# A decoder layer over 16 sequences: the last down products in parts, five norms applied on another engine, a split moved, fillers ahead of two transpositions, and a new order of steps

### What does this kernel compute?

```python
x = _layernorm(x + _L0_attn_ref(x, L0_attn_w_qkv, L0_attn_w_o))          # softmax(q k^T / 16, causal) v, then @ w_o
x = _layernorm(x + _L0_xattn_ref(x, ctx_1024, ctx_1024, ...))            # softmax(q k^T / 4) v, then @ Wo.T + bo
x = _layernorm(x + _L0_ffn_ref(x, w_gate, w_up, w_down))                 # (silu(x wg^T) * (x wu^T)) wd^T

def _layernorm(x, axis=-1, eps=1e-05):
    m = jnp.mean(x, axis=axis, keepdims=True)
    v = jnp.var(x, axis=axis, keepdims=True)
    return (x - m) / jnp.sqrt(v + eps)
```

### What does the change do?

For sequences 14 and 15 the down step becomes three part steps of 8 matmuls, one for each third of the hidden width; they accumulate in the bank pair that scores or logits used, and the last one announces its two halves of the tokens one by one. The last third of the hidden width of sequence 15 is split by ScalarE and VectorE (the step "low") in place of GpSimd. Five of the 48 norms (the self norms of sequences 1 and 15, the cross norm of 15, the last norms of 14 and 15) are applied by VectorE, half by half, and the last norms of 14 and 15 are stored half by half. The other 43 norms stay on GpSimd, but multiply by the reciprocal deviation and add a shift, for which two more small operations are made. Eight matmuls of 512 columns whose result is overwritten stand ahead of the x1 transpositions of sequences 1 and 15. Besides, many places of steps and the delays by engine (LATER) are changed; these tables are shown in part.

```diff
 FILLERS = {-0.35: 10, 10.05: 4, 11.05: 4, 12.05: 4, 13.05: 4}
+
+TAIL = (SEQS - 2, SEQS - 1)
+LOWS = ((SEQS - 1, KK - 1),)
+APPLIED = (("s", 1), ("s", SEQS - 1), ("c", SEQS - 1), ("y", SEQS - 2), ("y", SEQS - 1))
+FILLED = {("transpose", "x1", 1, 0): 8, ("transpose", "x1", SEQS - 1, 0): 8}
...
 PLACES = {
...
-    ("norm", "c"): ("c", 22.6), ("transpose", "x2"): ("c", 26.4), ("gate", "", 0): ("c", 28.6), ("up", "", 0): ("c", 30.5),
-    ("gate", "", 1): ("c", 30.95), ("up", "", 1): ("c", 31.4), ("gate", "", 2): ("c", 32.8), ("up", "", 2): ("c", 32.8), ("down", ""): ("c", 35.9),
-    ("norm", "y"): ("c", 36.4),
+    ("norm", "c"): ("c", 22.4), ("transpose", "x2"): ("c", 26.5), ("gate", "", 0): ("c", 28.6), ("up", "", 0): ("c", 30.5),
+    ("gate", "", 1): ("c", 30.75), ("up", "", 1): ("c", 31.4), ("gate", "", 2): ("c", 32.8), ("up", "", 2): ("c", 32.8), ("down", ""): ("c", 35.9),
+    ("norm", "y"): ("c", 36.4), ("low", "", 2): ("c", 25.9), ("part", "", 0): ("c", 32.9), ("part", "", 1): ("c", 27.9),
+    ("part", "", 2): ("c", 31.9), ("apply", "s"): ("s", 21.4), ("apply", "c"): ("c", 24.9), ("apply", "y"): ("c", 34.9),
...
 ELSEWHERE = {
...
+    ("low", "", 2): {0: 27.4, 1: 26.8, 3: 28.9, 12: 27.9, 14: 27.4, 15: 26.9}, ("part", "", 0): {14: 30.4, 15: 27.0},
+    ("part", "", 1): {1: 29.9, 2: 30.9, 14: 30.55, 15: 27.1}, ("part", "", 2): {0: 31.7, 2: 31.8, 3: 31.7, 14: 30.6, 15: 27.2},
...
-LATER = {"act": {}, "dve": {"transpose": 0.62, "project": 0.62, "gate": 0.62, "up": 0.62, "value": 0.52, "maxima": 0.1}, "pool": {"up": 0.2, "split": 0.3, "transpose": 0.2}, "sp": {}}
+LATER = {"act": {}, "dve": {"transpose": 0.62, "project": 0.62, "gate": 0.62, "up": 0.62, "value": 0.62, "maxima": 0.1}, "pool": {"transpose": 0.3, "up": 0.3, "split": 0.3}, "sp": {}}
...
                 if (kind, what) == ("norm", "y"):
-                    sp.wait_ge(sem["normed"], AFTER[step, "normed"])
-                    sp.dma_start(token_rows(out, n), rows[n % ROWS][:]).then_inc(sem[f"stored{n % ROWS}"], 16)
+                    if (what, n) in APPLIED:
+                        for m in range(TT):
+                            sp.wait_ge(sem["applied"], AFTER[("apply", what, n, 0), "applied"] - TT + 1 + m)
+                            sp.dma_start(token_rows(out, n)[:, m, :], rows[n % ROWS][:, m, :]).then_inc(sem[f"stored{n % ROWS}"], 16)
+                    else:
+                        sp.wait_ge(sem["normed"], AFTER[step, "normed"])
+                        sp.dma_start(token_rows(out, n), rows[n % ROWS][:]).then_inc(sem[f"stored{n % ROWS}"], 16)
             for b in range(ROWS):
...
+                for _ in range(FILLED.get(step, 0)):
+                    nc.tensor.matmul(bank, w_hi[:, 0, 0, 0:P], w_hi2[:, 0:2 * SEQ], start=True, stop=True)
                 if kind == "transpose":
-                    pe.wait_ge(sem["normed"], AFTER[("norm", {"x1": "s", "x2": "c"}[what], n, 0), "normed"])
+                    ready, value = normal({"x1": "s", "x2": "c"}[what], n)
+                    pe.wait_ge(sem[ready], value)
...
+                if kind == "part":
+                    if i == 0:
+                        user = [s for s in EXPS if SIDE[s] == TAIL_SIDE[n]][-1]
+                        pe.wait_ge(sem["exps"], AFTER[user, "exps"])
+                    ready, value = rounded(n, i)
+                    pe.wait_ge(sem[ready], value)
+                    for m in range(TT):
+                        tok = slice(m * P, (m + 1) * P)
+                        for k in (2 * i, 2 * i + 1):
+                            for part in (h_hi, h_lo):
+                                last = nc.tensor.matmul(sides[TAIL_SIDE[n]][:, m, 0:D], part[:, k, tok], down_w[:, k, :],
+                                                        start=(k == 0 and part is h_hi), stop=(k == HK - 1 and part is h_lo))
+                        if i == KK - 1 or m == TT - 1:
+                            last.then_inc(sem["parts"], 1)
...
+                if kind == "low":
+                    act.wait_ge(sem["drained"], AFTER[("up", "", n, i), "drained"])
+                    act.wait_ge(sem["parts"], AFTER[("part", "", n - 1, i), "parts"])
+                    mine = hidden[GATE_AT["gate", "", n, i] % 2]
+                    nc.scalar.activation(h_hi[:, 2 * i:2 * i + 2, :], mine[:], ACT.Identity).then_inc(sem["high"], 1)
...
-                        freed = ("up",) + GATES[at - 2][1:]
-                        dve.wait_ge(sem["hidden"], AFTER[freed, "hidden"])
+                        freed, value = rounded(*GATES[at - 2][2:])
+                        dve.wait_ge(sem[freed], value)
...
+                if kind == "low":
+                    mine = hidden[GATE_AT["gate", "", n, i] % 2]
+                    hi, lo = (t[:, 2 * i:2 * i + 2, :] for t in (h_hi, h_lo))
+                    dve.wait_ge(sem["high"], AFTER[step, "high"])
+                    nc.vector.tensor_tensor(lo, mine[:], hi.bitcast(f32), ALU.subtract).then_inc(sem["hidden_late"], 1)
+                if kind == "apply":
+                    mine, mo = rows[n % ROWS], moments[what]
+                    dve.wait_ge(sem["normed"], AFTER[("norm", what, n, 0), "normed"])
+                    for m in range(TT):
+                        nc.vector.tensor_scalar(mine[:, m, :], mine[:, m, :], mo[:, m, 0:1], rstd[:, m:m + 1],
+                                                ALU.subtract, ALU.mult).then_inc(sem["applied"], 1)
+                if kind == "norm" and what == "y" and n in TAIL:
+                    mine = rows[n % ROWS]
+                    for m in range(TT):
+                        dve.wait_ge(sem["parts"], AFTER[("part", "", n, KK - 1), "parts"] - TT + 1 + m)
+                        settle(nc.vector.scalar_tensor_tensor(out=mine[:, m, :], in0=sides[TAIL_SIDE[n]][:, m, 0:D], scalar=0.5 * QSCALE ** 3,
+                                                              in1=mine[:, m, :], op0=ALU.mult, op1=ALU.add))
+                        settle(nc.vector.bn_stats(bn[:, m, :], mine[:, m, :]))
+                    nc.vector.bn_aggr(moments[what][:, 0, :], bn[:, 0, :])
+                    nc.vector.bn_aggr(moments[what][:, 1, :], bn[:, 1, :]).then_inc(sem["stats"], 1)
+                elif kind == "norm":
                     added = ("down", "", n, 0) if what == "y" else ("output", what, n, 0)
...
-                if kind == "up":
+                if kind == "up" and (n, i) not in LOWS:
                     gate = ("gate",) + step[1:]
                     mine = flat(hidden[GATE_AT[gate] % 2])
...
-                    if n:
+                    if n - 1 in TAIL:
+                        pool.wait_ge(sem["parts"], AFTER[("part", "", n - 1, i), "parts"])
+                    elif n:
                         down = ("down", "", n - 1, 0)
...
                 if kind == "norm":
                     mine, mo = rows[n % ROWS], moments[what]
                     pool.wait_ge(sem["stats"], AFTER[step, "stats"])
+                    earlier = NORMS[NORMS.index(step) - 1]
+                    if NORMS.index(step) and earlier[1:3] in APPLIED:
+                        name, value = normal(earlier[1], earlier[2])
+                        pool.wait_ge(sem[name], value)
+                    if (what, n) in APPLIED:
+                        settle(nc.gpsimd.tensor_scalar(ve[:], mo[:, :, 1], EPS, None, ALU.add))
+                        nc.gpsimd.tensor_tensor(rstd[:], ve[:], half[:], ALU.pow).then_inc(sem["normed"], 1)
+                        continue
+                    nc.gpsimd.tensor_scalar(minus[:], mo[:, :, 0], -1.0, None, ALU.mult)
                     settle(nc.gpsimd.tensor_scalar(ve[:], mo[:, :, 1], EPS, None, ALU.add))
                     settle(nc.gpsimd.tensor_tensor(rstd[:], ve[:], half[:], ALU.pow))
+                    settle(nc.gpsimd.tensor_tensor(shift[:], minus[:], rstd[:], ALU.mult))
                     for m in range(TT):
-                        last = nc.gpsimd.tensor_scalar(mine[:, m, :], mine[:, m, :], mo[:, m, 0:1], rstd[:, m:m + 1], ALU.subtract, ALU.mult)
+                        last = nc.gpsimd.tensor_scalar(mine[:, m, :], mine[:, m, :], rstd[:, m:m + 1], shift[:, m:m + 1], ALU.mult, ALU.add)
                     last.then_inc(sem["normed"], 1)
                 if (kind, what) == ("transpose", "x1"):
                     mine = rows[n % ROWS]

```

More of the change, by code:

```diff
@@ L53, with stands @@
     ("normalise", "c", 0): ("c", 19.5), ("normalise", "c", 1): ("c", 20.51), ("turn", "c"): ("c", 21.4), ("output", "c"): ("c", 22.4),
[3 rows of a table removed]
[4 rows of a table added]
 }
 ELSEWHERE = {
[5 rows of a table removed]
[L65 to L68, removed]
[4 rows of a table removed]
-}
-LATER = {"act": {}, "dve": {"transpose": 0.62, "project": 0.62, "gate": 0.62, "up": 0.62, "value": 0.52, "maxima": 0.1}, "pool": {"up": 0.2, "split": 0.3, "transpose": 0.2}, "sp": {}}
[6 rows of a table added]
+    ("gate", "", 1): {0: 28.75, 1: 30.65, 2: 30.95, 12: 30.85, 13: 29.7, 14: 28.7, 15: 25.75},
```

(52 more changed lines are left out.)

### What does the profiler show before the change?

The page is one execution under the profiler, slowest core; times in us unless marked ns, Lnnn a source line. Parts: engine busy times, 40 slices in busy tenths (PEclk is TensorE's granted clock), DMA queues, the critical chain, the costliest instruction groups (busy, mean ns, idle before and its releaser), DMA issues.

```text
span 892.1 us, 19002 instructions
## 1 busy us (share of the span) xinstructions
PE 781.0 (88%) x7674; PEld 626.6 (70%) x7674; DVE 569.2 (64%) x933; ACT 404.3 (45%) x617; POOL 425.7 (48%) x524
## 2 busy tenths in 40 slices
PE   5779668899998989999999999999989989779874
PEld 5556456677786777777777778777868777556664
DVE  1526246667777777777786767777766678475452
ACT  2224422554545545454555554555534454355320
POOL 3413542136455463636373745556462647214564
PEclk9779768999999999999999999999988999799997
DMA  8975537755746475765747475746466362350000
GB/s 186 149 135 96 71 54 98 101 90 81 108 68 109 60 109 77 107 84 90 103 69 106 67 108 75 113 64 111 62 94 85 54 115 37 65 56 3 13 13 25
DMA packets 72871, 73.80 MB, mean 83 GB/s; under 512 B 8208, under 2 KB 66384, under 8 KB 72784
## 3 DMA queue, kind: packets, MB, share of 16 engines
q1 hardware_dynamic: 71920, 71.53, 52.8%
q10 hardware_dynamic: 864, 1.05, 0.5%
HBM read 17.43 MB, written 4.19 MB: 24 GB/s over the span
## 4 chain that ended last, share of the span: by engine, by line
PE 65%; DVE 17%; POOL 8%; issue 3%; ACT 2%; DMA 2%; SPq 2%; POOLq 0%; DVEq 0%
PE general L409 17%; DVE row_max L697 10%; PE general L565 9%; PE summed L518 8%; PE general L575 6%; PE score L473 4%; PE logit L500 4%; PE score L486 4%; POOL rows L812 4%; PE score L475 4%; PE general L534 3%; PE score L477 2%; DMA stack_ks<-p_lo 2%; POOL probs L794 1%; DVE p_lo L680 1%
## 5 line engine op out<-in xcount | busy, mean ns | idle before, releaser
L697 DVE TENSOR_REDUCE row_max<-score 128x4 f32<-128x1024 f32 (+1 forms) x251 | 274.1, 1092 | 148.5 <-PE score L486 93.9
L635 ACT ACTIVATE probs<-logit 128x768 f32<-128x768 f32 (+1 forms) x250 | 228.9, 916 | 178.9 <-PE logit L500 177.1
L794 POOL TENSOR_SCALAR_AFFINE_SELECT probs<-probs 128x512 f32<-128x512 f32 x128 | 81.2, 640 | 142.9 <-ACT probs L635 142.6
L565 PE MATMUL general<-t_hi_x,gate_up 128*128 128x256 f32 x384 | 97.2, 292 | 2.4 <-DVE t_lo_x L671 2.1
L565 PE MATMUL general<-t_lo_x,gate_up 128*128 128x256 f32 x384 | 92.8, 281 | 0.0
L628 ACT COPY o_un<-summed 128x256 f32<-128x256 f32 x128 | 47.7, 373 | 76.2 <-PE summed L518 74.8
L565 PEld LDWEIGHTS general<-t_hi_x,gate_up 128*128 128x128 f32 x384 | 73.4, 191 | 4.3 <-DVE t_lo_x L671 2.3
L809 POOL TENSOR_SCALAR ve<-moments_s 128x2 f32<-128x2 f32 x16 | 3.8, 235 | 152.2 <-DVE moments_s L751 152.2
L565 PEld LDWEIGHTS general<-t_lo_x,gate_up 128*128 128x128 f32 x384 | 73.6, 192 | 0.0
L409 PE MATMUL general<-t_hi_x,w_hi 128*128 128x256 f32 x192 | 60.9, 317 | 13.1 <-POOL t_lo_x L779 11.7
L473 PE MATMUL score<-stack_kc,stack_qc 48*128 48x256 f32 x448 | 57.8, 337 | 12.8 <-DVE row_max L697 9.3
(11 more groups left out here) (130 smaller groups left out, 1966.6 us busy)
## 6 DMA issues: line engine op xcount, KB each, us to landing
stack_qs<-p_hi SPq DMA_DIRECT2D x66, 128.0 KB, 4.2
stack_ks<-p_hi SPq DMA_DIRECT2D x66, 128.0 KB, 4.2
stack_qc<-p_hi SPq DMA_DIRECT2D x60, 128.0 KB, 4.2
stack_kc<-p_hi SPq DMA_DIRECT2D x60, 128.0 KB, 4.1
stack_qs<-p_lo SPq DMA_DIRECT2D x34, 128.0 KB, 5.2
stack_ks<-p_lo SPq DMA_DIRECT2D x34, 128.0 KB, 5.3
landed_ctx<-ctxt_dram SPq DMA_DIRECT2D x16, 256.0 KB, 4.5
rows<-x_dram SPq DMA_DIRECT2D x16, 256.0 KB, 5.3
```

The costliest lines, as they stand in the source:

```text
L565: last = nc.tensor.matmul(two(bank)[:, c, :], gate_up[:, int(kind == "up"), k, h * P:(h + 1) * P], part[:, k, :], start=(k == 0 and part i ...
L635: nc.scalar.activation(probs[:, PAIR_AT[step], :, 0:width], sides[SIDE[step]][:, :, 0:width], ACT.Exp, scale=CROSS_SCALE if what == "c" el ...
L697: nc.vector.tensor_reduce(dst, src, AX, ALU.max, negate=True).then_inc(sem["row_max"], 1)
L794: nc.gpsimd.affine_select(out=blocks, in_=blocks, compare_op=ALU.is_ge, fill=0.0, base=0, pattern=[[0, 2], [0, 2], [1, P]], channel_multip ...
```

### What were the times without the change?

| | |
|---|---|
| time, median of 3 runs (lowest, highest) | 892.62 us (890.35, 896.49) |
| the profiled execution, its span | 893.86 us, 892.1 us |
| TensorE busy | 781.0 us, 88% |
| VectorE busy | 569.2 us, 64% |
| ScalarE busy | 404.3 us, 45% |
| GpSimd busy | 425.7 us, 48% |
| 50 to 110 us: TensorE busy, granted clock | 48.46 us, 0.81 |
| 110 to 170 us: TensorE busy, granted clock | 47.10 us, 0.79 |
| 240 to 600 us: TensorE busy, granted clock | 341.06 us, 1.00 |
| 870 to 893 us: TensorE busy, granted clock | 10.61 us, 0.72 |

### What was predicted before the run?

TensorE was taken to set the time in the middle, a chain of waits through several engines at the ends. Gains of 10.6 us, less 2 for longer norms, plus 1 for fillers, made 9.6 us: 883 us, 8 in 10 between 875 and 891.

### What happened to the run time?

New time over old: 0.9602, so faster.

| | before | after |
|---|---|---|
| time, median (lowest, highest) | 891.54 us (890.35, 896.49) | 857.96 us (852.33, 859.65) |
| ratio to before, 95% interval | 1 | 0.9602 (0.9542, 0.9662) |
| the profiled execution, its span | 893.86 us, 892.1 us | 852.33 us, 850.6 us |
| GpSimd busy | 425.7 us | 374.0 us |

The kernel became 33.6 us faster by the medians.

A forecast was written before the change was run, and what follows sets the result against it.

The forecast's parts named there:

- Two more small operations lengthen each of 43 norms by some 0.5 us: Norms staying on GpSimd: two added operations of about 0.24 us each, counted four times on the chain, 2 us of cost.
- In the middle TensorE sets the time, and the change leaves its work there as it is: Middle of the run: TensorE busy 341.06 of 360 us at full clock, so the change acts only at the two ends.
- The start: Self norm of sequence 1, applied in halves on VectorE: a wait of TensorE shortened by 1.7 us.
- The end: Sequences 14 and 15: down products 3.1 and 3.4 us, addition and statistics by halves 0.7, last norm on VectorE 1.7.
- The fillers, 1 us: Eight matmuls placed in waits they fit into; the clock they may hold up was given 1 us of gain.
- The bound on the other side: Slower case: longer norms hold up the chain all 43 times, 11 us more, 903 us; slower by over 1% had chance 0.05.

### Why was the prediction wrong?

It was predicted that the kernel gets 9.6 us faster, to 883 us, between 875 and 891. It got 33.6 us faster, to 857.96 us. No single part is the main cause: the two largest, the new places (12.5 us, a term of nothing in the forecast) and the cheaper norm (8.1 us, forecast as 2 us of cost), make 20.6 of the 33.6 us. Measured each by itself, by the medians, the new places of the steps gave 12.5 us (the kernel before with the new tables alone took 878.79 us against 891.31), the cheaper form of the norm 8.1 us (883.23 us alone; 8.4 us lost when it was undone in the changed kernel), the end in parts 6.7 us (864.64 us when undone), the fillers 1.4 us, which is within the noise. That is 28.7 of 33.6 us. The three other norms that went to VectorE, and what the parts do for one another, were not run by themselves; the 5 us left for them can't be told from nothing, as the interval of each ratio is 3 to 6 us to either side, and the ratios to before give 11.1, 9.1, 9.2 and 5.1 us for the four, 34.5 of 35.5.

- **"Two more small operations lengthen each of 43 norms by some 0.5 us": wrong in sign.** The step priced what the norm gains in operations and left the row operations at their old price. A multiplication and an addition took 0.56 us for a half where the subtraction and the multiplication took 1.23, so a norm became shorter by 2 x 0.67 less about 0.5, or 0.8 us. With three forms side by side in one kernel, the two with a subtraction took 1.23 us and the addition with a multiplication 0.55. And the norm did stand on the chain: in the steady stretch it held up a masking behind it on GpSimd once for each sequence, and with the new form alone the distance from one sequence to the next fell from 47.98 to 47.54 us, some 4 us over the steady stretch. The forecast charged 2 us; 8.1 were gained.
- **"In the middle TensorE sets the time, and the change leaves its work there as it is": incomplete.** TensorE's 95% busy share in that stretch hid that once in each period the chain went through GpSimd.
- **The places were given no term at all.** This is the largest error, 12.5 us. The moves pay among the last sequences: the trace with them alone is level with before until the cross norm of sequence 10 (0.7 us) and 12.4 us ahead at that of 15. One of them was isolated: the cross norm of 14 no longer stands on GpSimd ahead of the splits that the down step of 13 waits for. Alone it took a wait of 3.7 us off TensorE and saved 4.9 us by the medians (7.6 by the ratio). A second, the later query projection of sequence 14 (sq), held the clock at 1.00 from 650 to 700 us and yet saved nothing alone: the lead it had gained was gone again behind the next long wait. These two with a later transposition for sequence 15 took 883.84 us, 7.4 us less (2 to 18 by the interval), and their trace gains 8.8 of the 11.6 us that all the new places gain there. The rest has no shown cause.
- **The start, 1.7 us for the self norm of sequence 1 on VectorE: right in the wait, and mis-sized in what follows.** TensorE stood 5.6 us ahead of the transposition before, and 3.8 in the changed kernel without the fillers. But for TensorE's clock behind that wait the forecast had no more than the 1 us that it gave the fillers. From 110 to 140 us the changed kernel does 235 matmuls at a granted clock of 1.00, where the kernel before does 158 at 0.61. At the statistics of the self norm of sequence 2 (146 us) the changed kernel's trace is 15.7 us ahead, without the fillers 11.0, and with the new form of the norm alone 5.8. Traces of kernels that do the same up to there as the one before lie from 2.2 us behind to 4.0 ahead of it, so how the 15.7 us divide among the form, VectorE and the fillers isn't shown.
- **The end (the down products in parts, the last norms on VectorE), 8.9 us: right in size.** The two stretches that were priced lost 9.0 us in the traces (7.3 to 4.5 us around the down product of 14, 23.1 to 16.9 us from the first gate product of 15 to the end), and gave the same 9.0 back when the end was undone, which cost 6.7 us by the medians. The 2.8 us of the first (3.1 forecast) came by another path than a shorter product: in its place the chain now finishes the cross norm of 15. VectorE needed 0.41 us for half a norm, not 0.35.
- **The fillers, 1 us: not resolved.** Without them the kernel took 859.37 us, 1.4 us more by the medians and 5 by the ratios, and neither can be told from nothing here.
- **The bound on the other side was worked out from the term with the wrong sign**: it allowed for the longer norms to cost more, and no case was named in which they are shorter or the places gain. Where the range of 875 to 891 came from isn't said.

### What carries over to other kernels?

An operation is priced by its own row, with its own arithmetic: before a changed form is called more expensive because it has more instructions, its long instruction needs a measured time in that very form, and on GpSimd here a subtraction in it cost more than twice an addition. In a kernel where each engine works through a fixed list, a table of places is no mere detail of a change: an operation of 2.4 us that stands ahead of a split on the same engine is a wait of TensorE, and where the clock fell with it (0.64 for 1.00) the product behind it took half as much again (4.53 us for 3.06). A gain at one wait can be lost again at the next one, as with the one move that saved nothing alone, so several such moves are best measured together too.

### What did the runs show of the hardware?

- GpSimd's two-step row operation over 128 x 256 float32 took 554 ns as add and multiply, 559 as multiply and add (in the changed kernel), 1226 as multiply and subtract, and 1225 as subtract and multiply. The Trainium skill, "GPSIMD Engine Reference", section 3.1, prices elementwise work by the inputs and the operations per element and names no difference between an addition and a subtraction; the two differ by 2.2 times here, and the measurement decides.
- VectorE took 406 to 414 ns for the same shape as subtract and multiply, no more than for its other operations on half the rows (418 to 428 ns).
- The same order of work took different times in the first part of a run. Two kernels that differ from the one before only in steps of the last sequences (one with the query projection of sequence 14 later, one with three groups of steps of 14 and 15 later) had the cross norm of sequence 1 at 3.0 us before and 2.4 us behind its time in that kernel's trace. In four executions of the changed kernel the mean granted clock was 0.971, 0.973, 0.979 and 0.982, and the times 859.44, 859.65, 856.47 and 852.33 us. This scatter sets how small a part can be told apart here.
